# Four fused layers on one core: joining maxima in PSUM, opening jobs split into single products, and a convolution moved from GpSimd to VectorE

## The chip, the core and the metric

The kernel runs on one core of a Trainium2 chip. Its engines work in parallel, each on its own instruction list, and meet through semaphores: TensorE (PE; matrix products, into PSUM), VectorE (DVE), ScalarE (ACT), GpSimd (POOL), and SyncE (SP), which issues DMAs. The metric is the device time of one execution in microseconds (us). TensorE has two clock levels, 1.2 and 2.4 GHz; the trace gives the granted level as a share of full speed.

## The reference, cut to what matters

The input is two images of 32 x 32 tokens with 128 channels (1024 tokens each, float32). Four layers follow each other; n is a layer's input:

```python
# L0: neighbourhood attention, 7x7, 8 heads of 16, then projection, gate, residual, layer norm
attn = softmax(q . k_neighbours + bias);  out = (attn . v) @ proj_w + proj_b
gate = sigmoid(relu(n @ g1_w + g1_b) @ g2_w + g2_b)
y = n + out * gate
x = (y - mean(y)) / sqrt(var(y) + 1e-5) * ln_g + ln_b
# L1: depthwise 3x3, centre tap masked to 0, plus the input
x = depthwise_conv3x3(x, kernel with centre 0) + x
# L2: full attention, 8 heads of 16, keys and values over the image padded by reflection
energy = einsum('bhdq,bhdk->bhqk', q, k);  attn = softmax(energy)
x = gamma * (attn . v) + x
# L3: spectral mixing (AFNO), Galerkin attention and an MLP, each with layer norms
```

## The kernel before, in words

Channels lie on the 128 partitions, tokens along the columns, in tiles of 512 (NT = 4 tiles for both images, TOK = 1024 columns for one). PSUM has eight banks of 512 float32 columns, `ps[:, bank, :]`. Every engine's program is written out by hand in its order; a wait names a semaphore and a count. Nearly all products pass one helper (L442), so their rows carry its line; the transposes of L0 carry L600, those of the maxima L782.

**L0** goes through 32 units (steps), of two or three key blocks. In step s TensorE turns the weights of unit s-1 (`l0_turn`, banks 4 and 5), multiplies them with the values (bank 6), makes the scores of unit s+1 (banks 0 to 3), and ends with one job in bank 7 (`l0_job`): value projections, the gate, softmax denominators, projections, the centring and the variance of the layer norm. ScalarE takes the exponentials of the scores (`weights0`, L1107), copies the first and third transposed block (`turned0`, L1115), and reads out most jobs (`job0`, L1101 to 1168); VectorE reads out the others. In ScalarE's program a step runs: exponential 0, first block, exponential 1, third block, exponential 2, `job0(s - 1)`, exponential 3.

**L1, first image**: three taps on TensorE as products with diagonal matrices (PE_TAPS), six on VectorE (L1433), added at L1438. Then the first two of four projections (`project2`), each split into a high and a low part: ScalarE writes the low half (`low2`, L1205), VectorE the high one (`high2`, L1375).

**L2** has 128 periods in 16 phases of eight (a phase: one half of an image's queries, for one of four pairs of heads per image). The second image's periods begin at 64; its stacks of head groups are made by `natural2`, a read-out on ScalarE (`xb`), a split on GpSimd (`natural`, L1730 and L1732) and 24 DMAs on SP's queue. A period holds, on TensorE, "first" scores into two banks, from which VectorE takes the row maxima (L1385), the scores again with the maxima subtracted, twelve periods later (`l2_second`, AHEAD), and the products with the values; ScalarE takes the exponentials (L1250). At the end of a phase `maxima(m)` joins its 16 columns of maxima to 8 (L1362) and splits them into a high and a low part (L1368, L1370); TensorE transposes them in the entry "max" (`l2_turn`, L782), and VectorE adds the result to the stacked queries (L1391). The table `L2_JOBS` says after which period's "first" other work stands: the remaining denominators, values, projections, the second image's heads, gate, centring and variance. `l2_order` makes one list of entries from it, which TensorE, ScalarE and VectorE each walk. Entries take pairs of banks 0 to 3 in turn (`slot`); `LOOSE` ones have banks of their own. Before a pair is written again TensorE waits, in `slot_free`, for its reader's count:

```python
if kind in ("first", "max"):
    pe.wait_ge(sem("p1"), taken[e])
```

**L1, second image**: after the gate GpSimd adds the residual, normalises (L1739, L1741), copies the centre tap (L1744) and runs eight taps, each a product into a scratch buffer and an addition (L1750, L1752). Its order: four denominator products `normalised0(4..7)` (L1682), `weighted(0)`, `natural(1)`, the residual, four memsets (`blank(2)`), the taps, `natural(2)`, `weighted(1)`, `natural(3)`. The projection of `nproj` 2 at period 44 waits for its last tap. The last entry "max" stands at the end of period 127.

**L3** follows and is left as it is.

Of the kernel before, what the change touches and what calls it, by code (L numbers as in the profile page):

```python
# [25 lines left out]
C = 128  # L26
# [135 lines left out]
def place_constants():  # L162
    at, parts, n = {}, [], 0
    for name, a in shape_constants().items():
# [32 lines left out]
def l2_order():  # L197

    order, ends = [], []
    for r in range(PERIODS):  # L200
        order.append(("first", r, 0))
        if r % 8 == 1 and r > 8:
            order.append(("max", r // 8 - 1, 0))
        for kind, i, parts in L2_JOBS.get(r, ()):
            order += [(kind, i, k) for k in range(parts)]
        if r == PERIODS - 1:
            order.append(("max", PH - 1, 0))
        ends.append(len(order))
# [8 lines left out]
    return order, slot, done, at, ends  # L217
# [15 lines left out]
def build(nc, io):  # L233
# [4 lines left out]
    with ctx:  # L238
# [89 lines left out]
        nhi, nlo = rounded("nhi", "r_prt", 1024, [C, 1024]), rounded("nlo", "r_prt", 2048, [C, 1024])  # L328
# [42 lines left out]
        tapped = r_tab[:, W3N:W3N + 2048]  # L371
# [81 lines left out]
        order, slot, taken, at, ends = l2_order()  # L453
        conv_end = len(PE_TAPS) - 1
        PJ = (4, 6, 6, 4)

# [51 lines left out]
        def _(pe):  # L508

            def project2(j, bank):  # L510
                pr, a = j // 2, 1 - j % 2
                o = W2A[("wq2", "wk2")[a]][0] + C * pr
                for t in range(2):
                    last = mm(ps[:, bank + t, :], w2[:, o:o + C], x2[:, tile(t)])
                last.then_inc(sem("pj2"), 1)
# [214 lines left out]
            pe.wait_ge(sem("sig"), NT)  # L730
# [13 lines left out]
            pe.wait_ge(sem("x2_ready"), 2)  # L744
            for j in range(2):
                project2(j, PJ[j])

            def slot_free(c):
# [4 lines left out]
                if kind in ("first", "max"):  # L753
# [1169 lines left out]
```

## Time and profile before

| | us |
|---|---|
| median of two runs | 611.02 (609.56 to 612.49) |
| the profiled execution, device time | 609.89 |
| its span in the trace | 608.1 |
| TensorE busy | 531.5 (87%) |
| VectorE busy | 404.9 (67%) |
| ScalarE busy | 357.4 (59%) |
| GpSimd busy | 118.5 (19%) |

Mean granted clock 0.926. Busy shares are averages over all four layers; each stretch has its own limits. Times in rows are us from the start of the span. A row's "idle before" names what the engine had waited for last. The first maxima of L2 start at 174.4.

### The profile page before, as it was taken

How to read it: one execution, taken by the hardware profiler on the slowest of the kernel's cores; microseconds unless marked ns; L12 is line 12 of the kernel's file. 1: busy time of each engine (PE TensorE's matmuls, PEld its weight loads, DVE VectorE, ACT ScalarE, POOL GpSimd, SP SyncE). 2: the span in 40 equal slices, each digit the busy share in tenths (PEclk: the TensorE clock that was granted, in tenths of full speed). 3: DMA queues.
4: the chain of work that ended last, by engine and by line, in shares of the span. 5: the costliest groups of instructions: out<-in, count | busy, mean ns of one | idle time of the engine just before them, and what ended most of it. 6: DMA issues, size and time to landing. Idle time of an engine off the chain costs nothing.

```text
span 608.1 us, 10571 instructions
## 1 busy us (share of the span) xinstructions
PE 531.5 (87%) x4132; PEld 286.3 (47%) x4132; DVE 404.9 (67%) x733; ACT 357.4 (59%) x686; POOL 118.5 (19%) x80
## 2 busy tenths in 40 slices
PE   6889988888778888989999999989879997567997
PEld 2655664555324333334333333334465574443886
DVE  2546654357737767775889999933837565956986
ACT  2677776677233275555788787788636524306543
POOL 3000000123914719993020000001600000000000
PEclk9999999799779697579999999999999997769999
DMA  8700000000000410001432000004000000000000
GB/s 297 303 2 2 1 2 1 2 2 2 0 0 0 84 23 1 2 1 35 72 57 50 1 1 2 1 1 183 0 2 2 0 2 2 0 0 0 1 35 35
DMA packets 5522, 18.31 MB, mean 30 GB/s; under 512 B 1632, under 2 KB 1760, under 8 KB 5088
## 3 DMA queue, kind: packets, MB, share of 16 engines
q1 hardware_dynamic: 5472, 17.63, 10.1%
q8 instruction: 33, 0.54, 0.4%
q14 instruction: 17, 0.14, 0.1%
HBM read 11.85 MB, written 1.05 MB: 21 GB/s over the span
## 4 chain that ended last, share of the span: by engine, by line
PE 59%; DVE 15%; ACT 13%; POOL 8%; issue 3%; DMA 1%; SPq 0%; ACTq 0%; POOLq 0%
PE ps L442 52%; DVE mx L1385 6%; PE ps L600 6%; POOL r_tab L1750 4%; POOL x L1752 3%; ACT r_p L1115 2%; ACT r_p L1107 2%; DVE xt L1525 1%; DVE x L1433 1%; ACT r_p L1079 1%; ACT r_p L1081 1%; DVE r_p L1592 1%; DVE r_prt L1586 1%; DVE r_prt L1596 1%; ACT r_stk L1097 1%
## 5 line engine op out<-in xcount | busy, mean ns | idle before, releaser
L1385 DVE TENSOR_REDUCE mx<-ps 128x2 f32<-128x1024 f32 x128 | 155.2, 1222 | 39.1 <-PE ps L442 38.1
L1250 ACT ACTIVATE r_p<-ps 128x512 f32<-128x512 f32 x256 | 140.1, 598 | 69.0 <-PE ps L442 66.9
L442 PE MATMUL ps<-stkr 50*128 50x512 f32 (+1 forms) x384 | 91.3, 498 | 11.1 <-DVE stkr L1375 2.6
L442 PE MATMUL ps<-r_p,r_v 128*32 128x256 f32 (+3 forms) x1344 | 99.9, 384 | 0.9 <-ACT r_o L1254 0.7
L442 PEld LDWEIGHTS ps<-stkr 48*128 48x128 f32 (+1 forms) x384 | 37.4, 205 | 64.9 <-ACT r_p L1250 28.0
L1461 DVE CUSTOM_DVE_ANT_0 r_p<-ps,r_tab 128x209 f32<-128x209 f32 (+1 forms) x128 | 44.9, 401 | 32.6 <-PE ps L442 32.6
L1107 ACT ACTIVATE r_p<-r_p,mx 128x209 f32<-128x209 f32 (+1 forms) x128 | 57.8, 483 | 3.0 <-DVE mx L1461 2.9
L442 PEld LDWEIGHTS ps<-r_p,r_v 128*32 128x32 f32 (+3 forms) x1344 | 28.7, 111 | 53.5 <-ACT r_p L1250 28.6
L1115 ACT ACTIVATE r_p<-ps 95x512 f32<-95x512 f32 (+2 forms) x48 | 28.5, 593 | 34.7 <-PE ps L600 34.7
L600 PE MATMUL ps<-cst,r_p 128*95 128x128 f32 (+2 forms) x320 | 45.0, 281 | 1.8 <-ACT r_p L1107 1.1
L600 PEld LDWEIGHTS ps<-cst,r_p 128*95 128x95 f32 (+2 forms) x320 | 36.6, 151 | 19.1 <-ACT r_p L1107 9.5
L1469 DVE COPY r_p<-ps 95x512 f32<-95x512 f32 (+1 forms) x32 | 22.0, 687 | 23.4 <-PE ps L600 23.4
L1350 ACT ACTIVATE r_stk<-ps,vec 128x512 f32<-128x512 f32 x32 | 22.0, 688 | 22.3 <-PE ps L442 21.6
L442 PE MATMUL ps<-r_o,cst 64*128 64x256 f32 (+1 forms) x104 | 30.2, 504 | 1.9 <-ACT r_stk L1158 1.3
L442 PE MATMUL ps<-stk3r 50*128 50x512 f32 (+1 forms) x128 | 30.4, 459 | 0.2
L1682 POOL TENSOR_TENSOR r_o<-r_o,r_stk 128x512 f32<-128x512 f32 x8 | 10.1, 1269 | 104.2 <-ACT r_stk L1154 91.0
L442 PE MATMUL ps<-xt,w 128*128 128x512 f32 (+1 forms) x40 | 20.2, 695 | 7.8 <-DMA xt<-in_xT 4.7
L1768 POOL TENSOR_SCALAR r_tab<-r_tab,cst 128x512 f32<-128x512 f32 x2 | 3.8, 1899 | 114.1 <-DMA r_tab<-in_w 114.1
L442 PE MATMUL ps<-r_stk 16*128 16x266 f32 (+1 forms) x256 | 22.4, 420 | 1.7 <-ACT r_stk L1097 1.7
L1640 DVE TENSOR_TENSOR hidlo<-r_stk,hidhi 128x512 fp32r<-128x512 f32 x32 | 22.2, 692 | 1.1
L1750 POOL TENSOR_SCALAR r_tab<-pad,vec 128x1024 f32<-128x1024 f32 x8 | 22.8, 2850 | 0.0
L442 PEld LDWEIGHTS ps<-r_o,cst 64*128 64x128 f32 (+1 forms) x104 | 14.0, 199 | 13.3 <-issue 7.8
(201 smaller groups left out, 828.2 us busy)
## 6 DMA issues: line engine op xcount, KB each, us to landing
r_tab<-in_tab SPq DMA_DIRECT2D x4, 836.0 KB, 14.2
r_tab<-in_w SPq DMA_DIRECT2D x1, 2688.0 KB, 10.1
stkr<-nhi SPq DMA_DIRECT2D x32, 64.0 KB, 2.3
cst<-in_cst SPq DMA_DIRECT2D x1, 1252.5 KB, 19.0
r_tab<-in_tab SPq DMA_DIRECT2D x2, 532.0 KB, 7.2
r_tab<-in_tab SPq DMA_DIRECT2D x1, 1064.0 KB, 10.5
xt<-in_xT SPq DMA_DIRECT2D x4, 256.0 KB, 7.4
stkr<-nlo SPq DMA_DIRECT2D x16, 64.0 KB, 2.3
```

The costliest lines, as they stand in the source:

```text
L442: return nc.tensor.matmul(out, lhsT, rhs, start=start, stop=stop, **kw)
L600: last = nc.tensor.transpose(ps[0:n, 4 + kb % 2, C * h:C * (h + 1)], score[:, u % 2, h, o:o + n], ident)
L1107: nc.scalar.activation(score[:, u % 2, h, 0:n], score[:, u % 2, h, 0:n], ACT.Exp, bias=mx[:, HG * (u % 2) + h:HG * (u % 2) + h + 1], scale ...
L1115: nc.scalar.activation(pt[0:n, 3 * (u % 2) + kb, :], ps[0:n, 4, :], ACT.Copy).then_inc(sem("ptA"), 1)
L1250: nc.scalar.activation(pa2[:, u % 12, :], ps[:, l2_bank(u), :], ACT.Exp).then_inc(sem("exp2"), 1)
L1350: nc.scalar.activation(hidraw[:, cnt % GRING, :], ps[:, cnt % 6, :], ACT.Gelu, bias=vv(f"bup{cnt % FF}")).then_inc(sem("gelu"), 1)
L1385: v.tensor_reduce(mx[:, o:o + 2], ps[:, bank:bank + 2, :], AXIS.X, ALU.max).then_inc(sem("p1"), 1)
L1461: v.tensor_tensor_reduce(score[:, u % 2, h, 0:n], ps[:, h, 0:n], table(rb, half, HG * g + h), -1.0, 3.0e38, ALU.add, ALU.min, mx[:, i:i + ...
L1469: v.tensor_copy(pt[0:n, 3 * (u % 2) + 1, :], ps[0:n, 5, :]).then_inc(sem("ptD"), 1)
L1640: v.tensor_tensor(hidlo[:, s, :], hidraw[:, g, :], hidhi[:, s, :].bitcast(F32), ALU.subtract).then_inc(sem("hidlo"), 1)
L1750: g.tensor_scalar(w, src[i], vv(f"kc{i}"), None, ALU.mult).then_inc(sem("tap1"), 1)
L1752: g.tensor_tensor(dst, dst, w, ALU.add).then_inc(sem("x2b" if j == 7 else "tap1"), 1)
```

## The change

Five edits, in one kernel.

1. **Maxima.** The join of a phase's 16 columns becomes one reduction that writes eight columns into the first bank of the phase's last scores; both splits read them there. The last "first" of a phase counts a semaphore of its own (`p8`), TensorE waits for `zmax` before it writes that bank pair again, and `freed` counts the others. The entry "max" of the last phase stands two periods later.
2. **Opening.** The four denominators leave the table: TensorE makes them ahead of the first image's convolution, ScalarE's logarithms and exponentials stand before `low2(0)`, and GpSimd waits for the first image (`x2_ready` 2) before its four products. Jobs of up to period 9 are single products; heads, gate, `nproj`, values, projections, centring and variance come in a new order. The buffers of `natural`'s two halves move; `low2(2)` waits for `nlo` 1. On GpSimd the residual now stands ahead of `natural(1)`.
3. **Convolution of the second image.** GpSimd keeps the normalisation (`norm0b`). VectorE does the eight taps, the first with the centre tap as its addend, behind the maxima of periods 21, 22, 24, 25, 26, 28, 29 and 30. `nproj` 2 moves from period 44 to 38, the values of the second image from 47 to 45.
4. **ScalarE in L0.** `job0(s - 1)`, the squares excepted, moves ahead of the first block's copy, exponential 2 ahead of the third block's copy.
5. **Squares in L0** wait for VectorE's copy (`cenb`) instead of the product (`cen`).

```diff
-L2_JOBS = {0: (("den", 4, 1), ("den", 5, 1)), 1: (("den", 6, 1), ("den", 7, 1)), 2: (("values", 0, 2),), 3: (("proj", 2, 1),), 5: (("proj", 3, 1),),
-           7: (("nproj", 1, 2),), 8: (("heads", 0, 2),), 10: (("gated", 0, 1),), 15: (("centre", 0, 2),), 16: (("centred", 0, 1),),
-           19: (("variance", 0, 2),), 44: (("nproj", 2, 2),), 47: (("values", 1, 2),), 60: (("nproj", 3, 2),)}
-LOOSE = (("den", 4), ("den", 5), ("den", 6), ("den", 7), ("values", 0), ("proj", 2), ("proj", 3), ("nproj", 1), ("heads", 0), ("gated", 0), ("centred", 0))
+L2_JOBS = {0: (("heads", 2, 1),), 1: (("heads", 3, 1),), 2: (("gated", 0, 1), ("nproj", 1, 1)), 3: (("nproj", 1, 2),),
+           4: (("values", 0, 1),), 5: (("values", 0, 2),), 6: (("proj", 2, 1),), 7: (("proj", 2, 2),), 8: (("proj", 3, 1),), 9: (("proj", 3, 2),),
+           10: (("centre", 0, 2),), 11: (("centred", 0, 1),), 14: (("variance", 0, 2),),
+           21: (("tap", 0, 1),), 22: (("tap", 1, 1),), 24: (("tap", 2, 1),), 25: (("tap", 3, 1),),
+           26: (("tap", 4, 1),), 28: (("tap", 5, 1),), 29: (("tap", 6, 1),), 30: (("tap", 7, 1),), 38: (("nproj", 2, 2),), 45: (("values", 1, 2),), 60: (("nproj", 3, 2),)}
+LOOSE = ("heads", "gated", "proj", "centred", "tap")
 ...
-    for r in range(PERIODS):
-        order.append(("first", r, 0))
+    for r in range(PERIODS + 2):
+        if r < PERIODS:
+            order.append(("first", r, 0))
         if r % 8 == 1 and r > 8:
             order.append(("max", r // 8 - 1, 0))
         for kind, i, parts in L2_JOBS.get(r, ()):
-            order += [(kind, i, k) for k in range(parts)]
-        if r == PERIODS - 1:
-            order.append(("max", PH - 1, 0))
+            order += [(kind, i, k) for k in (range(parts) if r > 9 else (parts - 1,))]
         ends.append(len(order))
-    slot, done, at, c, p = [], [], {}, -1, 0
+    slot, done, freed, at, c, p, f = [], [], [], {}, -1, 0, 0
     for kind, i, k in order:
-        loose = (kind, i) in LOOSE
+        loose = kind in LOOSE or (kind, i) in (("values", 0), ("nproj", 1))
         c += not (loose or k)
         p += kind in ("first", "max")
+        f += kind == "max" or kind == "first" and i % 8 < 7
         slot.append(-1 if loose else c)
         done.append(p)
+        freed.append(f)
         at[kind, i, k] = len(slot) - 1
 ...
-            pe.wait_ge(sem("sig"), NT)
+            for i in range(4, 8):
+                if i == 7:
+                    pe.wait_ge(sem("sig"), NT)
+                denominator(3, i)
 ...
             pe.wait_ge(sem("x2_ready"), 2)
+            pe.wait_ge(sem("lnd"), 8)
             for j in range(2):
-                project2(j, PJ[j])
+                for t in range(2):
+                    project2(j, t)
 
             def slot_free(c):
-                if kind in ("first", "max"):
-                    pe.wait_ge(sem("p1"), taken[e])
+                if kind == "first" and i % 8 == 7:
+                    pe.wait_ge(sem("zmax"), i // 8 + 1)
+                elif kind in ("first", "max"):
+                    pe.wait_ge(sem("p1"), freed[e])
 ...
                 elif kind == "heads":
-                    t = 2 + k
-                    pe.wait_ge(sem("sp2"), 4)
-                    pe.wait_ge(sem("og0"), 2 * t + 2)
-                    mm(ps[:, 4 + k, :], pwg[0], og(2 * t), stop=False)
-                    mm(ps[:, 4 + k, :], pwg[1], og(2 * t + 1), start=False).then_inc(sem("hb"), 1)
+                    pe.wait_ge(sem("sp2"), 1)
+                    pe.wait_ge(sem("og0"), 2 * i + 2)
+                    mm(ps[:, 2 + i, :], pwg[0], og(2 * i), stop=False)
+                    mm(ps[:, 2 + i, :], pwg[1], og(2 * i + 1), start=False).then_inc(sem("hb"), 1)
 ...
                     t = CEN[j]
-                    act.wait_ge(sem("cen"), t + 1)
+                    act.wait_ge(sem("cenb"), t + 1)
 ...
+                if s > 1 and s - 1 not in CEN:
+                    job0(s - 1)
                 if s <= NU:
                     turned0(s - 1, 0)
                 if s < NU:
                     weights0(s, 1)
+                    weights0(s, 2)
                 if s <= NU and len(BLOCKS[unit(s - 1)[1]]) == 3:
                     turned0(s - 1, 2)
-                if s < NU:
-                    weights0(s, 2)
-                if s > 1:
+                if s - 1 in CEN:
                     job0(s - 1)
 ...
+                if j == 2:
+                    act.wait_ge(sem("nlo"), 1)
 ...
+            act.wait_ge(sem("og0"), 4)
+            for i in range(4, 8):
+                act.wait_ge(sem("den"), i + 1)
+                nc.scalar.activation(rec(3, i), ps[:, i, :], ACT.Ln).then_inc(sem("lnd"), 1)
+                act.wait_ge(sem("lnd"), i + 1)
+                nc.scalar.activation(rec(3, i), rec(3, i), ACT.Exp, scale=-1.0).then_inc(sem("rec"), 1)
 ...
-            def maxima(m):
-                mc, w = mx[:, 16 * (m % 2):16 * (m % 2) + 16], mm16[:, 0:8]
+            def maxima(m, bank):
+                w = ps[:, bank, 0:8]
                 half = slice(TILE * (m % 2), TILE * (m % 2 + 1))
                 z, zr = (a[:, half].rearrange("p (g x) -> p g x", x=64) for a in (zmax, zmaxr))
-                dve.wait_ge(sem("p1"), taken[at["first", 8 * m + 7, 0]])
-                v.tensor_tensor(w, mc[:, 0:8], mc[:, 8:16], ALU.max).then_inc(sem("m16"), 1)
+                dve.wait_ge(sem("p1"), freed[at["first", 8 * m + 7, 0]])
+                dve.wait_ge(sem("p8"), m + 1)
+                v.tensor_reduce(w, mx[:, 16 * (m % 2):16 * (m % 2) + 16].rearrange("p (k g) -> p g k", k=2), AXIS.X, ALU.max).then_inc(sem("m16"), 1)
 ...
-                    v.tensor_reduce(mx[:, o:o + 2], ps[:, bank:bank + 2, :], AXIS.X, ALU.max).then_inc(sem("p1"), 1)
+                    v.tensor_reduce(mx[:, o:o + 2], ps[:, bank:bank + 2, :], AXIS.X, ALU.max).then_inc(sem("p1" if i % 8 < 7 else "p8"), 1)
                     if i % 8 == 7:
-                        maxima(i // 8)
+                        maxima(i // 8, bank)
 ...
+                elif kind == "tap":
+                    dst = x2[:, TOK:T].rearrange("p (r c) -> p r c", c=W)
+                    src = [pad[:, 1, a // 3:a // 3 + H, a % 3:a % 3 + W] for a in (TAPS1[i], 4)]
+                    if i == 0:
+                        dve.wait_ge(sem("lnout"), 4)
+                    else:
+                        dve.wait_ge(sem("tap1"), i)
+                    v.scalar_tensor_tensor(dst, src[0], vv(f"kc{TAPS1[i]}"), dst if i else src[1], ALU.mult, ALU.add).then_inc(sem("x2b" if i == 7 else "tap1"), 1)
 ...
+            pool.wait_ge(sem("x2_ready"), 2)
             for i in range(4, 8):
                 normalised0(i)
 ...
-                pool.wait_ge(sem("lnout"), 4)
-                g.tensor_copy(dst, src[4]).then_inc(sem("tap1"), 1)
-                done = 1
-                for j, i in enumerate((0, 1, 2, 3, 5, 6, 7, 8)):
-                    w = tapped[:, TOK * (j % 2):TOK * (j % 2 + 1)].rearrange("p (r c) -> p r c", c=W)
-                    if j > 1:
-                        pool.wait_ge(sem("tap1"), 2 * j - 1)
-                    g.tensor_scalar(w, src[i], vv(f"kc{i}"), None, ALU.mult).then_inc(sem("tap1"), 1)
-                    pool.wait_ge(sem("tap1"), 2 * j + 2)
-                    g.tensor_tensor(dst, dst, w, ALU.add).then_inc(sem("x2b" if j == 7 else "tap1"), 1)
-
-            weighted(0)
-            natural(1)
+
             pool.wait_ge(sem("yg"), 4)
             g.tensor_tensor(x2[:, TOK:T], x2[:, TOK:T], xt[:, TOK:T], ALU.add).then_inc(sem("y0"), 2)
-            pool.wait_ge(sem("y0"), 4)
+            natural(1)
+            weighted(0)
+            pool.wait_ge(sem("vsc"), 1)
             blank(2)
             pool.wait_ge(sem("blank"), blanks[0])
-            taps()
+            norm0b()
             natural(2)
             weighted(1)
             natural(3)
```

## Rows read from the trace of the kernel before

**Rows 1.** The page's strip of the granted clock, in 40 slices of the span.
```profile
PEclk9999999799779697579999999999999997769999
```

**Rows 2.** Windows: us, each engine's busy time (instructions), clock, DMA share, GB/s.
```profile
23.00:151.00 128.00, 112.14 (x1260) 72.98 (x1258) 69.25 (x281) 92.70 (x207) 11.00 (x10) 0.97 0.03 11
174.40:213.30 38.90, 34.30 (x116) 14.77 (x120) 25.48 (x26) 13.87 (x21) 19.90 (x12) 0.79 0.19 34
213.30:231.70 18.40, 15.51 (x124) 5.82 (x124) 13.64 (x14) 13.80 (x24) 5.68 (x4) 1.00 0.09 16
231.70:247.70 16.00, 14.69 (x84) 5.26 (x88) 11.42 (x13) 7.74 (x15) 15.75 (x7) 0.61 0.00 1
247.70:284.10 36.40, 33.80 (x224) 13.23 (x220) 23.30 (x26) 18.34 (x35) 28.21 (x12) 0.75 0.01 3
284.10:296.00 11.90, 11.53 (x110) 4.34 (x106) 10.88 (x12) 10.16 (x20) 1.90 (x1) 1.00 0.57 100
296.00:310.10 14.10, 13.54 (x108) 5.12 (x106) 10.74 (x14) 9.98 (x19) 3.41 (x2) 1.00 0.14 25
310.10:398.90 88.80, 87.47 (x788) 33.44 (x788) 85.38 (x95) 70.93 (x135) 0.00 (x0) 1.00 0.11 19
```
The engines stand in the order PE, PEld (weight loads), DVE, ACT, POOL.

**Rows 3.** VectorE in order of time: start, duration, line, operation, [idle before, releaser].
```profile
229.79 0.90 DVE L1368 TENSOR_SCALAR zmaxr<-mm 128x8 fp32r<-128x8 f32 x1
...
332.12 0.18 DVE L1368 TENSOR_SCALAR zmaxr<-mm 128x8 fp32r<-128x8 f32 x1
...
336.83 6.21 DVE L1385 TENSOR_REDUCE mx<-ps 128x2 f32<-128x1024 f32 x5 [0.24 <-PE ps L442]
```

**Rows 4.** Windows, columns as in rows 2: the long stretch at low clock.
```profile
235.36:255.84 20.48, 20.48 (x118) 7.01 (x114) 13.09 (x14) 10.25 (x20) 20.15 (x9) 0.50 0.01 1
```

**Rows 5.** TensorE in order of time, around that stretch, and the projection.
```profile
232.97 0.66 PE L782 MATMUL ps<-cst,zmaxr 128*128 128x128 f32 x4 [1.66 <-DVE mx L1385]
...
237.49 1.22 PE L442 MATMUL ps<-stkr 50*128 50x512 f32 x4
...
239.65 1.22 PE L442 MATMUL ps<-stkr 50*128 50x512 f32 x4
...
273.07 3.57 PE L442 MATMUL ps<-x,w 128*128 128x512 f32 x4 [0.54 <-POOL x L1752]
```

**Rows 6.** TensorE's waits, 23 to 151 us: total, times, longest; first and last.
```profile
PE ps L442 <- ACT r_v L1101: 2.7, 3, 0.9
...
PE ps L442 <- ACT r_v L1166: 0.5, 1, 0.5
```

**Rows 7.** One step of L0 in order of time: TensorE, then ScalarE.
```profile
28.57 1.04 PE L600 MATMUL ps<-cst,r_p 128*95 128x128 f32 x8
...
32.54 1.13 PE L442 MATMUL ps<-w,x 128*114 128x128 f32 x8 [0.91 <-ACT r_v L1101]
...
29.21 0.59 ACT L1115 ACTIVATE r_p<-ps 95x512 f32<-95x512 f32 x1 [0.84 <-PE ps L600]
...
31.91 0.58 ACT L1101 ACTIVATE r_v<-ps 114x512 f32<-114x512 f32 x1
```

**Rows 8.** TensorE in order of time: first convolution, and two denominators in the opening.
```profile
157.86 8.28 PE L442 MATMUL ps<-pad,r_v 128*128 128x512 f32 x12 [1.92 <-DVE pad L1419]
...
175.09 3.78 PE L442 MATMUL ps<-r_o,cst 128*128 128x512 f32 x4
```

**Rows 9.** VectorE in order of time: a high half, and the maximum behind the centring.
```profile
171.31 1.28 DVE L1375 SCALAR_TENSOR_TENSOR stkr<-ps,vec,lw 128x1024 fp32r<-128x1024 f32 x1 [3.38 <-ACT lw L1205]
...
213.32 1.22 DVE L1385 TENSOR_REDUCE mx<-ps 128x2 f32<-128x1024 f32 x1 [2.08 <-PE ps L442]
```

**Rows 10.** Groups by line: operation, shapes, count | busy, mean ns | idle before.
```profile
L1433 DVE SCALAR_TENSOR_TENSOR x<-pad,vec,x 128x1024 f32<-128x1024 f32 x5 | 6.4, 1285 | 0.2
...
L1682 POOL TENSOR_TENSOR r_o<-r_o,r_stk 128x512 f32<-128x512 f32 x8 | 10.1, 1269 | 104.2 <-ACT r_stk L1154 91.0
```

**Rows 11.** TensorE in order of time: the last phase's maxima.
```profile
399.61 0.63 PE L782 MATMUL ps<-cst,zmaxr 128*128 128x128 f32 x4 [1.45 <-DVE zmaxr L1370]
```

More of the change, by code:

```diff
@@ L204, in l2_order @@
         for kind, i, parts in L2_JOBS.get(r, ()):
-            order += [(kind, i, k) for k in range(parts)]
-        if r == PERIODS - 1:
-            order.append(("max", PH - 1, 0))
+            order += [(kind, i, k) for k in (range(parts) if r > 9 else (parts - 1,))]
         ends.append(len(order))
-    slot, done, at, c, p = [], [], {}, -1, 0
+    slot, done, freed, at, c, p, f = [], [], [], {}, -1, 0, 0
     for kind, i, k in order:
-        loose = (kind, i) in LOOSE
+        loose = kind in LOOSE or (kind, i) in (("values", 0), ("nproj", 1))
         c += not (loose or k)
         p += kind in ("first", "max")
+        f += kind == "max" or kind == "first" and i % 8 < 7
         slot.append(-1 if loose else c)
         done.append(p)
+        freed.append(f)
         at[kind, i, k] = len(slot) - 1
-    return order, slot, done, at, ends
+    return order, slot, done, freed, at, ends
 W3 = [("wq3", C), ("wk3", C), ("wv3", C), ("wo3", C), ("lkg", C), ("lkb", C), ("aw1", 2048), ("aw2", 512),
@@ L452, in build @@
         DEN, BC, HB, CEN, VAR = {20: 0, 22: 1, 24: 2, 26: 3}, {21: 0, 23: 1, 31: 2, 33: 3}, {25: 0, 28: 1}, {27: 0, 30: 1}, {29: 0, 32: 1}
-        order, slot, taken, at, ends = l2_order()
+        order, slot, taken, freed, at, ends = l2_order()
         conv_end = len(PE_TAPS) - 1
         PJ = (4, 6, 6, 4)
+        TAPS1 = (0, 1, 2, 3, 5, 6, 7, 8)
         def l2_bank(u):
@@ L508, in _, with project2 @@
         def _(pe):
-            def project2(j, bank):
+            def project2(j, t):
                 pr, a = j // 2, 1 - j % 2
                 o = W2A[("wq2", "wk2")[a]][0] + C * pr
-                for t in range(2):
-                    last = mm(ps[:, bank + t, :], w2[:, o:o + C], x2[:, tile(t)])
-                last.then_inc(sem("pj2"), 1)
+                mm(ps[:, PJ[j] + t, :], w2[:, o:o + C], x2[:, tile(t)]).then_inc(sem("pj2"), 1)
             def natural2(b, t, bank):
@@ L793, in l2_entry @@
                     l2_turn(i, bank)
-                elif kind == "den":
-                    pe.wait_ge(sem("sp2"), 1 if i < 6 else 2)
-                    denominator(3, i)
                 elif kind == "proj":
-                    if i == 2:
-                        pe.wait_ge(sem("lnd"), 8)
-                    else:
+                    if k == 0 and i == 2:
+                        pe.wait_ge(sem("xb"), 1)
+                    elif k == 0:
                         pe.wait_ge(sem("vev2"), 1)
-                    project2(i, PJ[i])
+                    project2(i, k)
                 elif kind == "nproj":
                     if i == 1:
-                        pe.wait_ge(sem("sp2"), 3)
+                        pe.wait_ge(sem("sp2"), 2)
                     elif i == 2:
@@ L869, in _ @@
                     l2_values(p - 2)
-                if q < PERIODS:
-                    for e in range(first + 1, ends[q]):
+                if q < PERIODS + 2:
+                    for e in range(first + 1 if q < PERIODS else ends[q - 1], ends[q]):
                         l2_entry(e)
@@ L1213, in l2_entry @@
                 bank = 2 * (slot[e] % 2)
-                if kind == "den":
-                    act.wait_ge(sem("og0"), 4)
-                    act.wait_ge(sem("den"), i + 1)
-                    nc.scalar.activation(rec(3, i), ps[:, i, :], ACT.Ln).then_inc(sem("lnd"), 1)
-                    act.wait_ge(sem("lnd"), i + 1)
-                    nc.scalar.activation(rec(3, i), rec(3, i), ACT.Exp, scale=-1.0).then_inc(sem("rec"), 1)
-                elif kind == "proj":
+                if kind == "proj" and k:
                     low2(i)
@@ L1732, in natural, with norm0b @@
                 g.tensor_tensor(nlo[:, :], xb, nhi[:, :].bitcast(F32), ALU.subtract).then_inc(sem("nlo"), 1)
-            def taps():
-                dst = x2[:, TOK:T].rearrange("p (r c) -> p r c", c=W)
-                src = [pad[:, 1, i // 3:i // 3 + H, i % 3:i % 3 + W] for i in range(9)]
+            def norm0b():
                 pool.wait_ge(sem("rs"), 4)
```

16 lines of the change are left out of this document (7 added, 9 removed).

## The prediction

> **What bounds the kernel now.** I read the page's strip first: the granted clock dips between 198 and 274 us, after a short dip at 109 [rows 1]. Then the stretches, those of the full attention cut where a phase's first maximum starts [rows 2]. A phase is eight periods, and five maxima without a gap take 6.21 us, 1.24 each [rows 3]. From 310.1 to 398.9 eight phases take 88.8 us, 11.1 each, and VectorE is busy for 85.4 of it: it bounds there, with TensorE (87.5) close beside. Phases 0 to 6, from 174.4 to 296.0, take 121.6 us; at 11.1 each they would take 77.7. The excess of 44 us is what the opening jobs, GpSimd's convolution and the low clock cost.
>
> Why the middle is slow: beside the convolution, the split of the joined maxima takes 0.90 us where it takes 0.18 otherwise [rows 3]; TensorE waits 1.66 us for the maxima, and at 235.36 the clock falls. For 20.48 us TensorE is then busy all the time at 1.2 GHz [rows 4], and a period takes 2.16 us (237.49 to 239.65), 0.92 more than at 2.4 GHz. The projection also waits there for GpSimd's last tap, until 273.07 [rows 5].
>
> In the first stage (23 to 151 us) TensorE idles 15.9 of 128 us [rows 2]; nine rows of its waits for ScalarE's job results (2.7, 2.7, 2.6, 2.1, 1.3, 1.0, 1.0, 0.6, 0.5) add up to 14.5 [rows 6]. One step shows how: TensorE's job at 32.54 waited 0.91 for ScalarE's copy of 31.91, while ScalarE had idled 0.84 ahead of its copy of the transposes at 29.21 [rows 7].
>
> **ScalarE's order in the first stage.** The job moves ahead of the first transposes' copy, and the third exponential ahead of the second copy; no work is added. The job's product is there when the transposes start, so its copy (0.58) fits into the idle 0.84. The bank is then free before TensorE comes to its next job: the step from 28.57 to 33.67 loses its 0.91 [rows 7]. Of the 14.5 us, 1.0 belongs to the squares, which keep their place (they now wait for VectorE's copy as well, which is done by then). In steps where the job is two operations (1.2 us by two of 0.59) it pushes the transposes by some 0.4. From 13.5 I take 11; bounds +1 (early jobs only delay copies) and -15.
>
> **Denominators ahead of the first image's convolution.** Four products of two passes each. Four passes took 3.78 us at half clock, so eight take 3.8 at full clock and 7.6 at half. TensorE had ended at 155.94 (1.92 before 157.86) [rows 8]; behind the products stand the convolution's twelve passes, 5.7 at full clock, so TensorE would end at 165.4. VectorE's taps (1.285 each [rows 10]) and two additions set the image's end now, at 167.93, where VectorE's idle of 3.38 before 171.31 began [rows 9]: covered. With the products at half clock TensorE ends at 169.2 and the last addition near 169.9, 2 late. I take +0.5, between 0 and +3. GpSimd now waits for the image before its four products (1.27 each, 5.1 [rows 10]): they end at 173.0, and the heads that want them come after 174.4. ScalarE's eight logarithms and exponentials (4.7 by 0.59) run beside the taps, where it has nothing else.
>
> **The opening, phases 0 and 1,** takes 38.9 us. The heads, four passes in each of two periods, take 3.8 each at the half clock that its start shows now [rows 8]: 7.6. The other 14 periods of 1.24 make 17.4; joins and one correction 1.7; VectorE's two high halves, gate and copy, 1.28 each at most [rows 9], 5.0; waits 3.5, of which the centring product alone cost 2.08 [rows 9]. Sum 35.2: -3.7, between 0 and -7. The single products (two passes, 0.95) hide under the maximum of 1.22. GpSimd's residual (2.5 by twice 1.27) goes ahead of the split, and ScalarE's third low half newly waits for that split; by these prices both come near 190, so a delay is small and stands among the waits. SP's 24 copies behind the split keep their order and are wanted at period 32 only.
>
> **The convolution.** GpSimd's copy, eight multiplications and eight additions go; VectorE gets eight operations of 1.285 [rows 10], 10.3 us on the engine that bounds. Phase 2 holds two: 11.1 + 2.6 = 13.7 (now 18.4, -4.7). Phase 3 six: 11.1 + 7.7 = 18.8 (now 16.0, +2.8). Phases 4 and 5 hold one dense job each (projection, values): 14.1 each, as phase 7 takes with its own (296.0 to 310.1): 28.2 (now 36.4, -8.2). Phase 6: 11.1 (now 11.9, -0.8). The first tap waits for GpSimd's normalisation, and all later maxima stand behind it on VectorE. From the variance (period 14) two ScalarE operations of 1024 columns (1.2 each) and two of GpSimd (at most 2.5 each) make 7.4 at most; the tap stands seven periods later (8.7 and a join), so it is covered by one to four microseconds; what is missing beyond that costs its own length, once.
>
> **The clock beside the taps.** A tapped period lasts 2.53 us and holds 1.24 of TensorE's work: 1.3 us idle, every time. Before the clock fell at 235.36 TensorE had idled 1.66 [rows 5]; phase 2, which kept 2.4 GHz, was busy 15.51 of 18.4 [rows 2], with shorter idles. So I expect a fall. Beside a tap it is free (2.16 is below 2.53); in the tap-free periods 23, 27, 31 and 32 to 37 it costs 0.92 each, 8.3, and 1.6 more in the projection at 38 (3.57 at mostly half clock). Bounds 0 and +9.9; the fall of before ended while TensorE worked without a gap [rows 4], as it does once the taps stop, so I take +5. The Trainium skill ("TensorE: Matmul & The Clock Gate", section "A second HAM failure mode: psum-queue depth-cycling") says that short regular idles between bursts of matmuls, from cycling PSUM banks, make the clock swing. By that rule the term is at its upper bound and the sum 595; by phase 2 of the trace it is zero and the sum 585.
>
> **Joining in the bank.** One reduction and two splits as before, now from PSUM, which has no row of its own at this size; the nearest are 0.18 in SBUF [rows 3] and, for 1024 columns from PSUM, 1.28 against 1.285 from SBUF [rows 9, 10]: no difference. Beside GpSimd it spares at most 0.7 per operation, already in the stretches above. New is that TensorE waits for both splits before it writes that bank again, about 0.18 later: of the 0.24 wait once a phase [rows 3] some slack stays. I take 0.13 in nine phases, +1.2; the write into PSUM is unseen, so bounds -2 (the 0.24 go in eight phases) and +2.5.
>
> **The last maxima** move two periods back: TensorE's wait of 1.45 at 399.61 [rows 11] goes, -1.4; bounds 0 and -2.
>
> **Sum.** -11 + 0.5 - 3.7 - 4.7 + 2.8 - 8.2 - 0.8 + 5 + 1.2 - 1.4 = -20.3. The profiled execution took 609.9 (1.1 below the median of the two runs, 611.0; I keep the profiled one): 589.6, so 590.
>
> **Rivals.**
> - The first stage doesn't shorten: the earlier job holds the transposes back as much as it frees the bank. For it: ScalarE is busy 92.7 of those 128 us [rows 2]. Against: its idle ahead of the copies [rows 7]. 590 + 11 = 601. Chance 0.14.
> - The clock holds: 590 - 5 = 585. For it: phase 2. Chance 0.14.
> - The low clock feeds itself. The phases' own products kept TensorE busy for 20.48 us at 1.2 GHz [rows 4]; if the projection at period 38 doesn't end that, each further period costs 0.92. From 22 periods beyond it the gain is gone (20.3 / 0.92); held up to the projection at 60 that is 22, and the other half of my clock term: 590 + 20 + 5 = 615, slower than now. Against: from 284.1 on the clock stays up [rows 2]. Chance 0.06.
> - The joins stay slow beside GpSimd, as one operand still lies in SBUF: about three more microseconds, 593. Chance 0.05.
>
> The forecast has 0.61, with 580 to 599 of its own (first stage 4, opening 3.5, clock 5 and join 2 either way, not all at one end). The range, 577 to 605, takes in 585, 593 and 601 and leaves out the self-feeding clock and the outermost ends. Less than 2%, 12.2 us of 611.0, can't be told from no change here: faster means under 598.8. That holds for nine tenths of the forecast, for 585 and 593, and a quarter of the 601 case; slower needs the clock that never recovers. So 0.77, 0.19 and 0.04.
>
> **What will show it.** Three-block steps of the first stage near 4.2 us, with no wait of TensorE for ScalarE's job copies. Phases 0 and 1 35 us, phases 2 to 6 14, 19, 14, 14 and 11 us, a little more where the clock is low. The tap's line on VectorE, with a wait below 0.5 before the first. The granted clock at 0.5 in part between the first tap and the projection, and 1.0 after it. Joins of 0.2 everywhere. No wait of a microsecond before the last transposes. The prediction is wrong if a three-block step stays near 5.1, if the first tap waits for GpSimd, or if the clock stays low past the projection.

## The result, and the profile after

The changed kernel takes **585.0 us** (median of 11 runs, 582.5 to 589.4) against 613.0 for the kernel before in the same sessions (10 runs): ratio 0.956, 95% interval 0.952 to 0.960, faster. The forecast was 590, within 577 to 605. The profiled executions, on whose stretches the sum was made, took 609.89 and 582.51; their spans are 608.1 and 580.7, a difference of 27.4 against 20.3 forecast. All ratios here compare undisturbed executions alone.

The busy time by stretch of the kernel after, columns as in [rows 2], cut at the same events; one more row, from 133.5 to 157.8, is what lies between the first stage and the first scores. The first stage ends here 4.9 us behind VectorE's first read of the last unit's scores (146.06 before, 128.57 after). At 174.4 before and 157.8 after TensorE's first scores of the full attention start (174.4, given above for the first maxima, is theirs; VectorE's first maximum comes 0.8 us later):

```profile
23.00:133.50 110.50, 107.67 (x1261) 71.89 (x1260) 69.46 (x281) 93.49 (x206) 11.51 (x10) 1.00 0.04 14
133.50:157.80 24.30, 18.02 (x73) 7.62 (x71) 16.11 (x14) 10.34 (x17) 19.90 (x16) 0.93 0.00 0
157.80:193.70 35.90, 29.98 (x108) 12.54 (x108) 25.49 (x28) 11.02 (x14) 14.75 (x8) 0.90 0.25 44
193.70:207.80 14.10, 12.48 (x110) 4.77 (x109) 13.06 (x15) 11.41 (x22) 3.57 (x2) 0.99 0.01 2
207.80:225.80 18.00, 16.10 (x100) 6.14 (x100) 17.46 (x20) 9.18 (x17) 0.00 (x0) 0.72 0.01 1
225.80:259.10 33.30, 32.34 (x219) 13.11 (x219) 21.66 (x26) 18.90 (x35) 5.31 (x3) 0.80 0.18 32
259.10:270.30 11.20, 11.20 (x105) 4.43 (x101) 10.69 (x13) 9.14 (x18) 0.00 (x0) 1.00 0.28 49
270.30:284.50 14.20, 13.70 (x105) 5.34 (x105) 10.78 (x14) 10.04 (x19) 3.42 (x2) 1.00 0.00 1
284.50:374.10 89.60, 89.48 (x798) 35.13 (x798) 85.33 (x94) 71.36 (x136) 0.00 (x0) 1.00 0.11 19
```

Row by row against [rows 2], with the forecast behind it:

| stretch | before | after | change | forecast |
|---|---|---|---|---|
| first stage | 128.0 | 110.5 | -17.5 | -11 |
| up to the first scores | 23.4 | 24.3 | +0.9 | +0.5 |
| phases 0 and 1 | 38.9 | 35.9 | -3.0 | -3.7 |
| phase 2 | 18.4 | 14.1 | -4.3 | -4.7 |
| phase 3 | 16.0 | 18.0 | +2.0 | +2.8 |
| phases 4 and 5 | 36.4 | 33.3 | -3.1 | -8.2 + 5 |
| phase 6 | 11.9 | 11.2 | -0.7 | -0.8 |
| phase 7 and the eight quiet phases | 102.9 | 103.8 | +0.9 | +1.2 |
| last maxima, up to the first products of L3 | 16.0 | 14.5 | -1.5 | -1.4 |
| L3 | 193.2 | 192.1 | -1.1 | 0 |

The rows add up to the 27.4. The first products of L3 start at 414.86 before and 388.56 after.

In the first stage TensorE's waits are nearly gone. All of them between 23 and 134 us (total, times, longest), against the 14.5 us of job results in [rows 6]:

```profile
PE ps L601 <- ACT r_p L1118: 1.4, 3, 1.1
PE ps L444 <- ACT r_v L1165: 1.0, 1, 1.0
PE ps L444 <- issue: 0.4, 1, 0.4
```

The step that answers [rows 7], TensorE and then ScalarE in order of time:

```profile
27.40 1.04 PE L601 MATMUL ps<-cst,r_p 128*95 128x128 f32 x8
...
30.39 1.13 PE L444 MATMUL ps<-w,x 128*114 128x128 f32 x8
31.35 1.04 PE L601 MATMUL ps<-cst,r_p 128*95 128x128 f32 x8
...
27.60 0.60 ACT L1104 ACTIVATE r_v<-ps 114x512 f32<-114x512 f32 x1
28.10 0.58 ACT L1118 ACTIVATE r_p<-ps 95x512 f32<-95x512 f32 x1
```

The job's copy (27.60) now precedes the transposes' copy (28.10), the job at 30.39 waits for nothing, and the next step starts after 3.95 us. The clock is 1.00 throughout the stretch; the low stretch near 109 us of [rows 1] is gone.

Beside the taps, VectorE in order of time, and the two low-clock stretches as windows:

```profile
198.83 3.70 DVE L1392 TENSOR_REDUCE mx<-ps 128x2 f32<-128x1024 f32 x3
202.45 1.28 DVE L1408 SCALAR_TENSOR_TENSOR x<-pad,vec 128x1024 f32<-128x1024 f32 x1
203.64 1.22 DVE L1392 TENSOR_REDUCE mx<-ps 128x2 f32<-128x1024 f32 x1
204.78 1.28 DVE L1408 SCALAR_TENSOR_TENSOR x<-pad,vec,x 128x1024 f32<-128x1024 f32 x1
```

```profile
207.57:217.81 10.24, 9.87 (x51) 3.77 (x51) 9.84 (x11) 3.96 (x7) 0.00 (x0) 0.50 0.00 1
228.05:241.70 13.65, 13.65 (x63) 4.67 (x63) 6.80 (x7) 5.92 (x11) 0.00 (x0) 0.50 0.00 0
```

No idle time stands before the first tap: GpSimd's normalisation had ended at 198.19. The clock falls twice, as feared; the second time TensorE is busy throughout, and the clock comes back within the projection (238.99 to 242.31).

### The profile page after: what moved, and what is told of

It is laid out like the page before. It is cut to its first block, busy times and chain, and to the rows that moved or that the text cites. A ratio compares the mean times of both kernels' runs of the same rounds, so it can differ in the third digit from the quotient of the medians.

```text
span 580.7 us, 10576 instructions
## 1 busy us (share of the span) xinstructions
PE 521.6 (90%) x4132; PEld 285.2 (49%) x4132; DVE 408.4 (70%) x741; ACT 358.9 (62%) x686; POOL 75.6 (13%) x63
## 4 chain that ended last, share of the span: by engine, by line
PE 77%; DVE 11%; ACT 7%; issue 3%; DMA 1%; SPq 0%; ACTq 0%; DVEq 0%
PE ps L444 68%; PE ps L601 6%; DVE mx L1392 3%; PE ps L790 2%; DVE xt L1540 1%; DVE x L1408 1%; ACT r_p L1082 1%; ACT r_p L1084 1%; DVE r_p L1607 1%; DVE r_prt L1601 1%; DVE r_prt L1611 1%; ACT r_p L1256 1%; DVE stkr L1382 1%; ACT lw L1211 1%; ACT r_p L1118 1%
## 5 line engine op out<-in xcount | busy, mean ns | idle before, releaser
L444 PE MATMUL ps<-r_p,r_v 128*32 128x256 f32 (+3 forms) x1344 | 98.1, 378 | 0.6 <-ACT r_o L1260 0.4
L601 PE MATMUL ps<-cst,r_p 128*95 128x128 f32 (+2 forms) x320 | 43.8, 276 | 2.2 <-ACT r_p L1118 2.1
L444 PE MATMUL ps<-r_o,cst 64*128 64x256 f32 (+1 forms) x104 | 26.5, 469 | 0.7 <-ACT r_o L1260 0.5
L444 PE MATMUL ps<-x,w 128*128 128x512 f32 x30 | 18.2, 723 | 3.3 <-issue 3.3
L444 PE MATMUL ps<-r_stk,r_tab 64*128 64x384 f32 (+1 forms) x96 | 19.4, 520 | 1.9 <-DVE r_stk L1557 1.9
L444 PE MATMUL ps<-cst,r_stk 128*32 128x64 f32 (+5 forms) x392 | 19.0, 256 | 0.9 <-issue 0.9
## 6 DMA issues: line engine op xcount, KB each, us to landing
r_tab<-in_tab SPq DMA_DIRECT2D x4, 836.0 KB, 14.1
```

What stands on the lines that cost most here:

```text
L444: return nc.tensor.matmul(out, lhsT, rhs, start=start, stop=stop, **kw)
L601: last = nc.tensor.transpose(ps[0:n, 4 + kb % 2, C * h:C * (h + 1)], score[:, u % 2, h, o:o + n], ident)
```

## The experiments

Each is a copy of the kernel after or before with the edit shown.

**ScalarE's old order in the kernel after.** The loop of the first stage is set back, the third exponential too (cut here):

```diff
-                if s > 1 and s - 1 not in CEN:
-                    job0(s - 1)
                 if s <= NU:
                     turned0(s - 1, 0)
 ...
+                if s > 1:
+                    job0(s - 1)
```

> The changed kernel with ScalarE's old order in the first stage, all else as changed. Theory: that order is worth 17.5 of the 27.4 us between the two traces, some 14 us of TensorE's waits for the job copies and 3.4 us of a low-clock stretch near 109 us that went with them. The time is then 600 to 604 (585 + 17), with nine waits of 0.5 to 2.7 us and the low clock back. Rival: the gain of that stage has another source (the squares' new wait, or a clock that merely happened to stay up in the profiled execution); the time is then below 594.

Measured: 606.3 us, ratio 0.988 (0.982 to 0.995). The waits are back; the first of them in the same view:

```profile
PE ps L444 <- ACT r_v L1104: 2.7, 3, 0.9
PE ps L444 <- ACT r_stk L1155: 2.7, 4, 1.1
```

VectorE's first read of the last unit's scores, with the old order and in the kernel after:

```profile
145.68 0.38 DVE L1475 CUSTOM_DVE_ANT_0 r_p<-ps,r_tab 128x209 f32<-128x209 f32 x1 [0.54 <-PE ps L444]
...
128.57 0.38 DVE L1476 CUSTOM_DVE_ANT_0 r_p<-ps,r_tab 128x209 f32<-128x209 f32 x1 [0.54 <-PE ps L444]
```

The clock is low from 108.6 to 115.4 again. The order is thus the larger part of the whole gain: some 20 us by the two ratios, 17 in the trace of that stage. The squares' new wait was left in, so it is not the source. The clock goes with the order in every trace here: in the five with the old order (before, this one, and three below) it falls between 106 and 110 us, in the nine with the new one it does not fall from 23 to 133 us.

**The job's place alone.**

```diff
                     weights0(s, 1)
-                    weights0(s, 2)
                 if s <= NU and len(BLOCKS[unit(s - 1)[1]]) == 3:
                     turned0(s - 1, 2)
+                if s < NU:
+                    weights0(s, 2)
```

> The changed kernel with only half of the new order: the job ahead of the first block's copy, but the third exponential again behind the third block's copy. Theory: the bank of the job is what TensorE waited for, so the job's place alone gives nearly all: 585 to 589. Rival: the exponential's place gives half, as it fills ScalarE's idle of 0.8 us ahead of the third block's copy in every three-block step (16 steps of up to 0.5): 592 to 595.

Measured: 590.0 us, ratio 0.962 (0.955 to 0.970), an interval that overlaps that of the kernel after. The trace decides: the last unit's scores come at 128.50, as with both halves. In the stage itself the exponential's place is worth nothing in these traces. Behind it phase 0 takes 17.2 instead of 15.7, at a clock that fell at 151.4 and 158.2; a run with both halves (GpSimd's taps with a later projection, below) shows the same 17.2, so that is not the exponential's doing.

**Scores made twice beside the taps.**

```diff
-                for e in (1, 0):
+                for e in (1, 0) * (2 if 21 <= r < 32 else 1):
```

> The changed kernel, in which TensorE makes the first scores of periods 21 to 31 twice into the same banks (0.5 us more of TensorE's work in each of eleven periods; the result is the same). Theory: the 5 us that phase 4 takes more than phase 2 (19.2 against 14.1) come from TensorE's idle time beside the taps, which lets the clock fall to 1.2 GHz at 207.6 and 228.1; with less idle it stays at 2.4 GHz, phase 4 takes 14.1 and phase 3 no more than 18.0: 579 to 581. Rival one: the clock falls at the 1.3 us that TensorE waits for the joined maxima at the end of phases 2 and 3, which stay: no change, 584 to 586. Rival two: the doubled work falls into a low clock and lengthens the periods: over 587.

Measured: 585.9 us, ratio 0.951 (0.946 to 0.957). Phases 3 and 4:

```profile
212.30:229.80 17.50, 14.54 (x114) 6.28 (x114) 17.33 (x20) 9.67 (x17) 0.00 (x0) 0.98 0.01 1
229.80:249.60 19.80, 19.21 (x95) 7.01 (x95) 10.91 (x13) 8.57 (x16) 0.50 (x1) 0.59 0.00 1
```

The first fall is gone (0.98 where it was 0.72), the second comes all the same, at 229.0, within TensorE's wait for the joined maxima:

```profile
229.93 1.22 PE L444 MATMUL ps<-stkr 48*128 48x512 f32 x3 [1.29 <-DVE zmaxr L1377]
```

So in this execution the first fall hung on the idle beside the taps: TensorE still waited 1.07 us for the joined maxima at 212.42, and the clock held. The time stays: what phase 3 gained, phase 4 lost. For the second fall that pointed to the wait of 1.3 us, which a later run shortens.

**The taps back on GpSimd.** The eight "tap" entries leave the table, `norm0b` goes on with GpSimd's copy, products and additions, and the projection and values return to periods 44 and 47:

```diff
-           21: (("tap", 0, 1),), 22: (("tap", 1, 1),), ...
-           ... 38: (("nproj", 2, 2),), 45: (("values", 1, 2),), 60
+           44: (("nproj", 2, 2),), 47: (("values", 1, 2),), 60
```

> The changed kernel with the second image's taps back on GpSimd, and the projection and values behind them back at periods 44 and 47. Theory: VectorE's eight taps cost 10.3 us on the engine that bounds, but GpSimd's chain of some 44 us costs more, by slowed joins, low clock and a late projection: phases 2 to 6 take about 82 us as before instead of 76.6, the time is 589 to 592. Rival: the chain now starts earlier and the joins, with an operand in PSUM, are no longer slowed; the taps on GpSimd then lie beside other work and the time falls, to 575 to 581.

Measured: 581.2 us, ratio 0.947 (0.941 to 0.952). The theory fell: with the taps on GpSimd the kernel is no slower, and 4 us faster by the medians, though the two intervals still touch at 0.952. Phases 2 to 5:

```profile
195.70:207.70 12.00, 11.67 (x110) 4.55 (x109) 10.91 (x13) 10.53 (x21) 10.88 (x6) 1.00 0.01 3
207.70:218.90 11.20, 11.20 (x101) 4.40 (x101) 10.70 (x13) 8.96 (x18) 11.03 (x5) 1.00 0.01 1
218.90:230.20 11.30, 11.30 (x101) 4.49 (x101) 10.78 (x14) 9.04 (x18) 11.13 (x5) 1.00 0.00 1
230.20:254.70 24.50, 16.64 (x116) 7.41 (x120) 10.77 (x13) 9.32 (x18) 16.52 (x8) 0.86 0.02 3
```

With GpSimd busy for 11.0 of 11.2 us the phases run at the quiet 11.2 and full clock. Only phase 5 pays: there TensorE waits 7.37 us for GpSimd's last tap.

**The joined maxima in PSUM, alone, in the kernel before.**

```diff
-                mc, w = mx[:, 16 * (m % 2):16 * (m % 2) + 16], mm16[:, 0:8]
+                w = ps[:, bank, 0:8]
```

with the counts that go with it.

> The kernel before with the first edit alone: the maxima joined and split in the bank of the phase's last scores (the last entry stays at period 127). Theory: an operand in PSUM is not slowed by GpSimd beside it, so the split of 0.63 to 0.90 us and of up to 1.05 falls to 0.2 in the phases beside GpSimd's taps; TensorE's waits at the phases' ends shrink with it, and where these let the clock fall at 235 us, the low clock goes too: 4 to 10 us less than before, 602 to 609 against 612. Rival one: the second split still reads its other operand from SBUF and stays slow: within 2 us of before. Rival two: the low clock there comes from the late opening, not from the joins: the splits shrink, the time by 1 to 3 us only.

Measured: 613.5 us, ratio 0.998 (0.994 to 1.002): no change. The splits shrank, though, beside GpSimd's taps:

```profile
238.66 0.18 DVE L1367 TENSOR_REDUCE ps<-mx 128x8 f32<-128x16 f32 x1
238.88 0.17 DVE L1373 TENSOR_SCALAR zmaxr<-ps 128x8 fp32r<-128x8 f32 x1
239.08 0.17 DVE L1375 SCALAR_TENSOR_TENSOR zmaxr<-ps,zmaxr 128x8 fp32r<-128x8 f32 x1
```

and phases 3 and 4 took 11.3 and 11.2 us at full clock. All of it came back as one wait, at the projection of period 44:

```profile
270.77 3.58 PE L444 MATMUL ps<-x,w 128*128 128x512 f32 x4 [14.20 <-POOL x L1757]
```

The chain of waits in that stretch (start, us, what) shows what bounds it: behind the variance's logarithm nineteen GpSimd pieces, from 223.21 to 270.64, with half a microsecond between two at most. Some of them:

```profile
223.21 2.38 POOL r_tab L1744
...
228.40 2.84 POOL r_tab L1755
...
268.29 2.35 POOL x L1757
270.64 0.14 issue
270.77 4.01 PE ps L444 x5
```

The chain of the kernel before runs the same way, from 225.43 to 272.93. So neither the slow joins nor the low clock of [rows 3 to 5] set the time there: GpSimd's chain did, and they were hidden under it.

**The joined maxima back in SBUF in the kernel after**, where TensorE waits for the last maximum (`p8`) and no longer for both splits.

> The changed kernel with the joined maxima in SBUF again; the bank is free once the last maximum of the phase is taken, no longer after both splits. Theory: with GpSimd idle at the joins, the place of the joined maxima is worth nothing in the quiet phases (11.2 us before and after); at the ends of phases 2 and 3 TensorE waits 0.7 instead of 1.3 us, which is too little to keep the clock up, as it also idles beside every tap: 584 to 586. Rival: it was that wait of 1.3 that let the clock fall; without it phase 4 takes 14.1 instead of 19.2 and the time is 579 to 581.

Measured: 588.8 us, ratio 0.956 (0.950 to 0.962), the ratio of the kernel after. The rival fell: at the end of phase 2 TensorE waited 0.59 us instead of 1.29 and the clock held, but it fell at 213.6, in a wait for a maximum behind a tap, and stayed low up to 247.7:

```profile
214.52 1.22 PE L444 MATMUL ps<-stkr 48*128 48x512 f32 x3 [1.24 <-DVE mx L1392]
```

The six executions lie between 583.0 and 591.7 at mean clocks of 0.947 to 0.927, the profiled one at 591.4, so the clock need not fall like this in each.

**GpSimd's taps with a later projection.**

```diff
-           44: (("nproj", 2, 2),), 47: (("values", 1, 2),), 60
+           51: (("nproj", 2, 2),), 54: (("values", 1, 2),), 60
```

> The changed kernel with the taps on GpSimd, as in the run before it of that kind, but with the projection behind them at period 51 instead of 44 and the values at 54 instead of 47. Theory: there the 10.5 us that phase 5 takes more than phase 7 are TensorE's wait for GpSimd's last tap at 243.6; seven periods later nothing waits, and the 24 copies behind the split still land before period 64: 570 to 573. Rival: the copies (some 17 us on SP's queue) land too late, and TensorE waits for them at period 64 instead: 577 to 581.

Measured: 571.3 us, ratio 0.928 (0.924 to 0.933), as expected. Phases 2 to 5 take 12.0, 11.2, 11.2 and 11.3; phases 6 and 7, which now hold the two dense jobs and the third, 16.0 and 14.9. The copies are just in time for period 64:

```profile
272.66 0.71 PE L443 MATMUL ps<-stkr 48*128 48x512 f32 x3 [0.67 <-DMA stkr<-nhi]
```

**The same, with TensorE's waits of the opening filled.** Four products that nobody reads stand behind the first image's convolution, two behind the first projections:

```diff
+            for t in range(4):
+                mm(ps[:, 2, :], kd[:, 0, :], pad[:, 0, 0:16, 0:W])
 ...
+            for t in range(2):
+                mm(ps[:, 2 + t, :], w2[:, 0:C], x2[:, tile(t)])
```

> The same with late projection, and with TensorE doing products that nobody reads while it waits for the first image (four) and for the first stacked queries (two). Theory: the low-clock stretches between 148 and 162 us come from these two waits of 3.3 and 2.6 us; with them filled the clock stays at 2.4 GHz, the two projections take 3.7 instead of 5.1 us and phase 0 no more than 15.7 instead of 17: 2 to 3 us less than the kernel without the extra products. Rival: the clock falls all the same, or not in most runs of either kernel, and the extra products delay the projections: 0 to 1 us more.

Measured: 567.5 us, ratio 0.9225 (0.918 to 0.927), the fastest kernel here by its median; its interval overlaps that of the one without the products by 0.003, so the 4 us between the medians are likely, not certain. The traces differ where the products stand; the projections without and with them:

```profile
149.77 6.74 PE L443 MATMUL ps<-x,w 128*128 128x512 f32 x8 [3.28 <-issue]
...
148.71 5.39 PE L443 MATMUL ps<-x,w 128*128 128x512 f32 x12
```

In the profiled executions, without them the clock is low from 149.1 to 155.9 and from 159.4 to 162.8, and the first heads take 3.5 us; with them the clock stays at 2.4 GHz up to 181.5, the 5.39 us hold the two products too, and phase 0 takes 15.7 instead of 17.2.

**The taps on VectorE, spread over every third period.** Periods 21 to 42, the projection at 46, the values at 49:

```diff
-           21: (("tap", 0, 1),), 22: (("tap", 1, 1),), 24: (("tap", 2, 1),), ...
+           21: (("tap", 0, 1),), 24: (("tap", 1, 1),), 27: (("tap", 2, 1),), ...
```

> The changed kernel with VectorE's eight taps spread over every third period, 21 to 42, the projection behind them at period 46 and the values at 49. Theory: what lets the clock fall beside the taps is how closely TensorE's idle times follow each other, not the wait for the joined maxima; with 1.3 us idle in every third period only, the clock stays at 2.4 GHz and the 5 us of phase 4 and part of phase 3 come back: 579 to 582, the eight taps themselves still costing 10 us over phases 2 to 5. Rival: any idle of 1.3 us lets it fall now and then, and the spread only moves the low stretches: 584 to 588.

Measured: 587.0 us, ratio 0.954 (0.948 to 0.958). The theory fell. After one wait, the only long one nearby, the clock fell at 212.69, and after another of 1.03 us at 243.41:

```profile
212.05 0.73 PE L444 MATMUL ps<-stkr 48*128 48x512 f32 x3 [1.15 <-DVE mx L1392]
```

```profile
212.69:229.75 17.06, 17.06 (x97) 5.83 (x96) 12.33 (x13) 8.58 (x16) 0.00 (x0) 0.50 0.01 1
243.41:257.06 13.65, 13.65 (x65) 4.96 (x64) 8.49 (x8) 5.92 (x11) 0.00 (x0) 0.50 0.00 0
```

**Three more unread products, at periods 11 and 12**, on top of the filled kernel:

```diff
+                if q in (11, 12):
+                    pe.wait_ge(sem("sp2"), 3)
+                    for t in range(q - 10):
+                        mm(ps[:, 7, :], w2[:, 0:C], x2[:, tile(t)])
```

> The kernel with taps on GpSimd, late projection and extra products at the opening (567.5), with three more products that nobody reads, at periods 11 and 12, where TensorE waits 1.4 us for a maximum and 2.2 us for VectorE's copy of the centred tile. Theory: the last low-clock stretch of the opening, 6.8 us from about 182, comes from these two waits; with them filled it goes, the variance product takes 2.0 instead of 3.4 us and phase 1 loses 2 to 3 us of its 19.9: 564 to 566. Rival: phase 1 waits for the chain of the layer norm, not for TensorE; the clock stays up and the time does not move: 567 to 568.

Measured: 568.2 us, ratio 0.9235 (0.918 to 0.929), not to be told from the filled kernel. Phase 1 does lose what was expected, 17.2 us instead of 19.9, at a clock of 1.00; in the same execution the clock fell once in the first stage (133.3 to 136.7), which the other was spared. So the fill works in its place and is not shown in the time.

**The later projection in the kernel before**, at period 55, with the joined maxima in PSUM and without.

> The kernel before with the maxima joined in the bank (the first edit alone) and with the projection behind GpSimd's taps at period 55 instead of 44, the values at 58 instead of 47 (and the next projection at 61 instead of 60). Theory: the first edit alone moved nothing because the whole second image hung on GpSimd's chain: what the joins and the clock gave in phases 3 and 4 (11.2 us each) went into the wait of phase 5 (31.4). With the projection out of that wait, phase 5 takes 11 to 14, and some 7 us come back as a wait for the copies ahead of period 64: 598 to 604 against 613.5. Rival: the wait comes back in full at period 55 or at 64: 610 to 614.

> The kernel before with the later projection and values alone, the maxima joined in SBUF. Theory: now the slowed joins and the low clock of phases 3 to 5 count, as no later wait takes their time back; the join and the place of the projection are worth more together than each alone: 606 to 610, at least 4 us above the kernel with both. Rival: the projection's place is all, the joins are hidden in either case: within 2 us of the kernel with both.

Measured: ratio 1.000 (0.991 to 1.009) with the join, 1.009 (1.001 to 1.018) without. For the first the rival held. Period 55 waits for nothing, but period 64 then waits for the copies, and 20 us at low clock follow:

```profile
301.82 1.19 PE L444 MATMUL ps<-stkr 48*128 48x512 f32 x3 [5.84 <-DMA stkr<-nhi]
```

```profile
299.53:320.01 20.48, 18.19 (x99) 6.32 (x99) 10.05 (x9) 8.58 (x16) 3.40 (x2) 0.50 0.41 72
```

There the chain starts too late for the place of the projection to help: its last tap ends at 275.71 and the projection stands at 276.47, so an earlier place could win 0.8 us. Whether the join is worth something in that setting stays open: the two differ by some 5 us, but each ratio rests on two executions and their intervals overlap.

The second edit and the place of the last maxima were not run alone; what is said of them rests on the stretches of the two traces.

## Why the prediction was right or wrong

**The direction, the range and most terms held.** The part up to the first scores, the opening, phases 2 and 3, phases 4 and 5 with the clock, phase 6 and the last maxima (TensorE's wait of [rows 11] is gone, the stretch behind the last maxima 1.5 us shorter) are each within 0.8 us of their terms. The first tap waited for nothing, the clock fell beside the taps and came back at the projection; phase 4 took 19.2 us, 5.1 more than the 14.1 that phase 5 took with its dense job, where the term was +5. That it came so near is luck in part: +5 was the middle between two bounds, 0 and +9.9. On the rule of the Trainium skill ("TensorE: Matmul & The Clock Gate", "A second HAM failure mode: psum-queue depth-cycling"): the trace agrees that the clock swings beside such idles, with two falls and two rises between 207.57 and 241.70; what it cost lay between the two ends weighed.

**The term of the first stage was too small:** -11 where -17.5 came, beyond even its bound of -15. The step that failed is the one that priced TensorE's waits alone. TensorE's idle time in the stage fell from 15.86 to 2.83 us, 13.0 less, not 11; and the low clock near 109 us, seen in [rows 1] and priced at nothing, went with the new order: the busy time fell by 4.5, from 112.1 to 107.7 us, with the same work. Of that the 6.8 us at half clock (109.1 to 115.9) explain at most 3.4; the remaining 1.1 stays open. With the old order both came back. The first rival (601, the stage doesn't shorten) falls with that.

**The joining in the bank** was put at +1.2 and cost 0.9. From the join of phase 7 to that of phase 15 eight quiet phases take 89.29 us before and 90.19 after:

```profile
309.59 0.17 DVE L1362 TENSOR_TENSOR mm<-mx 128x8 f32<-128x8 f32 x1
...
398.88 0.17 DVE L1362 TENSOR_TENSOR mm<-mx 128x8 f32<-128x8 f32 x1
...
283.96 0.18 DVE L1369 TENSOR_REDUCE ps<-mx 128x8 f32<-128x16 f32 x1
...
374.15 0.18 DVE L1369 TENSOR_REDUCE ps<-mx 128x8 f32<-128x16 f32 x1
```

That is 0.07 a phase, and 0.35 more once; with the join alone the eight take 89.88. The cause named for it, TensorE's wait for both splits, is not the one: with the joined maxima back in SBUF and that wait gone the eight take 90.26. What of the edit costs the 0.07 stays open. Its rival (joins still slow beside GpSimd) fell: 0.17 us each, with GpSimd busy 11.0 of 11.2 us.

**The reading of the slow middle was wrong.** It named the slowed joins, TensorE's wait and the low clock as why phases 2 to 5 are slow, and added the projection's wait as one thing more. The join alone took all three away from phases 3 and 4 and gained nothing, as the projection's wait then took 14.2 us. What bounded was GpSimd's chain from the second image's variance to its last tap; the windows couldn't show that, the chain of waits did. That the terms still came out is luck as to the cause: taking the taps off GpSimd removes the bound either way, and the phases were priced from the quiet ones. The quiet phases were read as VectorE's; of the chain that ended last in them 63% lay on TensorE before, and 98% after.

**What the prediction didn't weigh** is that the taps could have stayed. The change starts that chain 31 us sooner (the variance's logarithm at 191.95 instead of 222.94: 17.5 from the first stage, the rest from the opening), and from there GpSimd's 43 us (200.3 to 243.6 with the taps on it) lie beside phases 2 to 5 at no cost, if the projection stands behind them: 571.3 with it at period 51. Against that the third edit costs some 14 us by the medians, 17 by the ratios.

**The clock-holds rival** gave 585, the measured time, by a cause that didn't hold: the clock fell, and what came on top of the forecast came from the first stage. The self-feeding clock (615) did not come. Where exactly the clock falls stays open in part: doubling the scores removed one fall, another place for the joined maxima and the spread of the taps didn't, and each trace is one execution. A further 1.1 us of the 27.4 lie behind the attention, in a part that the change doesn't touch.

## What to carry to other kernels

Before work is taken off a slow engine, follow the chain of waits through that stretch: if the slow engine's chain can start sooner, or what waits for it can stand later, it can cost nothing, as it did here, while the same work on an engine that has no slack is paid. A wait of TensorE is to be priced with the low clock that may follow it; products that nobody reads, put where it would wait, can be cheaper than the wait with its low clock. Where several causes lie in one slow stretch, take one away alone: the others may be hidden beneath it.

## What the runs showed of the hardware

Beside GpSimd's passes, small operations on VectorE (128x8) with all operands in SBUF took 0.63 to 1.06 us in seven cases of the kernel before, and 0.17 to 0.19 in others. With the joined maxima in PSUM all nine beside GpSimd's taps took 0.17 or 0.18, though the join still read SBUF, and the second split read its other operand there and wrote there. And a clock that fell after a single idle of 1.15 us stayed at 1.2 GHz for 17 us in which TensorE had no gap at all.
